# A graph network kernel: block base columns read into registers without the range check

**Trace summary.** The page is one execution under the profiler, slowest core; times in us unless marked ns, Lnnn a source line. Parts: engine busy times, 40 slices in busy tenths (PEclk is TensorE's granted clock), DMA queues, the critical chain, the costliest instruction groups (busy, mean ns, idle before and its releaser), DMA issues.

```text
span 8235.2 us, 195696 instructions
## 1 busy us (share of the span) xinstructions
PE 6107.1 (74%) x30456; PEld 5012.4 (61%) x30456; DVE 3854.5 (47%) x16201; ACT 1747.0 (21%) x5956; POOL 6100.7 (74%) x6414
## 2 busy tenths in 40 slices
PE   5777777777666666666656666666669999999999
PEld 4666666666555555555544444444447888888887
DVE  7777777777633333333333333333334444444444
ACT  5333333333200000000001111111112222222222
POOL 6777777777477777777777777777777777777776
PEclk7555555555555555555555555555555555555555
DMA  4222222222322222222222222222222222222222
GB/s 115 68 68 68 67 68 68 68 68 68 83 66 65 65 65 65 65 65 65 65 62 72 72 72 72 72 72 72 72 69 76 79 79 79 80 79 80 79 79 72
DMA packets 568918, 594.14 MB, mean 72 GB/s; under 512 B 266347, under 2 KB 450713, under 8 KB 567994
## 3 DMA queue, kind: packets, MB, share of 16 engines
q0 software_dynamic: 204544, 419.14, 18.5%
q1 hardware_dynamic: 260218, 119.82, 5.9%
q10 hardware_dynamic: 103232, 47.35, 2.3%
HBM read 524.23 MB, written 61.32 MB: 71 GB/s over the span
## 4 chain that ended last, share of the span: by engine, by line
PE 30%; POOL 25%; issue 19%; SPq 11%; DVE 6%; DMA 5%; DVEq 2%; ACT 1%; POOLq 0%; ACTq 0%
PE bank L1451 30%; POOL ring L1020 25%; SPq L345 7%; DMA ring<-h_table,idx 4%; SPq L341 1%; SPq L1036 1%; SPq L389 1%; DVEq L309 1%; DVE U L562 1%; DVE U L561 1%; DMA idx<-in_src_cols 0%; DMA U<-u_table 0%; DVE U L587 0%; DVE U L585 0%; PE bank L1454 0%
## 5 line engine op out<-in xcount | busy, mean ns | idle before, releaser
L1020 POOL DMA_INDIRECT ring<-h_table,idx x4780 | 4557.1, 953 | 1545.8 <-issue 1431.9
L1451 PE MATMUL bank<-S,ring 128*128 128x32 f32 x12896 | 3076.6, 403 | 453.3 <-DMA ring<-h_table,idx 287.3
L1451 PEld LDWEIGHTS bank<-S,ring 128*128 128x128 f32 x12896 | 2870.9, 328 | 782.0 <-issue 722.2
L1020 POOL DMA_INDIRECT ring<-a_table,idx x1612 | 1532.9, 951 | 513.3 <-issue 512.1
L1350 ACT ACTIVATE U<-U,eps_c 64x1 f32<-64x1 f32 x606 | 178.4, 294 | 3474.3 <-DVE U L842 3216.9
L1451 PE MATMUL bank<-S,CD 64*128 64x128 f32 x3224 | 834.8, 438 | 10.4 <-DMA S<-b_table 8.9
L1451 PE MATMUL bank<-S,ones 128*1 128x32 f32 x3224 | 235.6, 237 | 733.1 <-DMA ring<-h_table,idx 691.7
L1451 PEld LDWEIGHTS bank<-S,CD 64*128 64x128 f32 x3224 | 717.2, 325 | 89.9 <-issue 76.8
L1304 ACT ACTIVATE U<-U 128x139 f32<-128x139 f32 x1612 | 492.7, 307 | 823.9 <-DVE U L562 815.4
L1451 PEld LDWEIGHTS bank<-S,ones 128*1 128x1 f32 x3224 | 173.7, 101 | 776.2 <-issue 776.0
L523 DVE TENSOR_TENSOR S<-iota,dloc 128x128 f32<-128x128 f32 (+1 forms) x1612 | 467.3, 290 | 320.8 <-issue 306.4
(11 more groups left out here) (216 smaller groups left out, 6630.7 us busy)
## 6 DMA issues: line engine op xcount, KB each, us to landing
ring<-h_table SPq DMA_DIRECT2D x5376, 0.5 KB
ring<-h_table,idx POOLq DMA_INDIRECT x4780
ring<-h_table ACTq DMA_DIRECT2D x1792, 0.5 KB
CD<-in_ea_rows SPq DMA_DIRECT2D x403, 64.0 KB
ring<-a_table,idx POOLq DMA_INDIRECT x1612
U<-u_table SPq DMA_DIRECT2D x1209, 8.7 KB
xh_table<-U ACTq DMA_DIRECT2D x202, 64.0 KB
U<-xh_table SPq DMA_DIRECT2D x202, 64.0 KB
```

Of the source, the lines that this page charges most:

```text
L1020: g.indirect_dma_start(out=ring[0:n, c, j, :], out_offset=None, in_=tables[l][:, :], in_offset=bass.IndirectOffsetOnAxis(ap=idx[0:n, p, k: ...
L1451: return nc.tensor.matmul(to, l_, r_, start=start, stop=stop)
```

**Starting point.**

| | us |
|---|---|
| median of 3 runs | 8239.8 (8232.25 to 8240.7) |
| profiled execution, its time | 8237.16 |
| profiled execution, its span | 8235.2 |
| GpSimd busy | 6100.7 (74%) |
| TensorE matmul busy | 6107.1 (74%) |
| VectorE busy | 3854.5 (47%) |
| ScalarE busy | 1747.0 (21%) |
| chain that ended last | PE 30%, POOL 25%, issue 19%, SPq 11%, DVE 6%, DMA 5%, DVEq 2% |

**Computes.**

```python
h = jnp.maximum(_layernorm(x, axis=-1), 0.0)
x = x + _L0_gnn_ref(...)  # attention: softmax over the edges of each destination, then BatchNorm
...
x = x + _L1_gnn_ref(...)  # mean of h[src], times W_neigh, plus h @ W_self + b
...
x = x + _L2_gnn_ref(...)  # sum of h[src] * edge_weight, times W
...
x = x + _L3_gnn_ref(...)  # relu([h[src], h[dst], e] @ W1.T + b1) @ W2.T + b2, summed, then relu, layernorm
```

**Change tried.** Three places that read a base into a register, `window_bases`, `finish_base` and `span_base`, no longer use `value_load`, which also checks at run time that the value lies in its range. They use the form with which the row fetches (`fetch_rows`) already read their indices, told to leave the check out. Which columns are read, when and by which engine stays. The one `value_load` of the flag in `by_mode` stays as it was.

```diff
--- before.py
+++ after.py
@@ -303,10 +303,16 @@
             return (oh_[:, 0:2 * TB * STACK * W].rearrange("p (k j w) -> p k j w", k=2, j=TB),
                     win_.bitcast(bf16)[:, 0:2 * NW * 3 * UC // STACK].rearrange("p (k w f) -> p k w f", k=2, w=NW), STACK)
 
+        def column_at(eng, of, top):
+
+            _, regs = nc.values_load_multi_w_load_instructions(
+                of, engines=(eng.engine,), min_val=0, max_val=top, skip_runtime_bounds_check_because="the bases are clamped where they are made")
+            return regs[0]
+
         def window_bases(eng, n, G):
 
             eng.sem_inc(s_junk["loads"], 1)
-            return [eng.value_load(base_i[0:1, bass.ds(n * TB + g, 1)], min_val=0, max_val=N - 1) for g in range(0, TB, G)]
+            return [column_at(eng, base_i[0:1, bass.ds(n * TB + g, 1)], N - 1) for g in range(0, TB, G)]
 
         def by_mode(eng, run):
 
@@ -386,14 +392,14 @@
             if at is not None:
                 return at
             eng.sem_inc(s_junk["loads"], 1)
-            return eng.value_load(base_w[0:1, bass.ds(k, 1)], min_val=0, max_val=N - FW)
+            return column_at(eng, base_w[0:1, bass.ds(k, 1)], N - FW)
 
         def span_base(eng, j, at):
 
             if at is not None:
                 return at
             eng.sem_inc(s_junk["loads"], 1)
-            return eng.value_load(base_w0[0:1, bass.ds(j, 1)], min_val=0, max_val=N - FW0)
+            return column_at(eng, base_w0[0:1, bass.ds(j, 1)], N - FW0)
 
         def all_spans(one):
             for j in range(FN0_ANY):
```

**Outcome.** Change in run time: +0.18%.

The kernel after took 8252.78 us (median of 18 runs, 8248.35 to 8256.51), the kernel before 8239.15 us in the same runs: a ratio of 1.0018, interval [1.0011, 1.0024], so 13.6 us or 0.18% slower. The profiled execution has a span of 8248.8 us against 8235.2.

The account below looks back on a forecast made before the run. The prediction took GpSimd's row gathers to bound every layer. From a gain of 3 to 28 us, mostly layer 0's, it took 8 us off 8239.8 us, giving 8232 us, range 8207 to 8246 us.

Parts of the forecast that it names:

- what bounds the kernel: All four layers: GpSimd's row gathers, 6392 transfers busy 6089.9 us plus 1944.0 us of issue, in a span of 8235.2 us.
- The change touches none of that: Claim that the change leaves the gathers' transfer and issue times alone and only takes sequencer steps from each base read.
- the term for longer gathers: All layers: transfers kept at 953 or 951 ns, with no lengthening counted in the forecast of 8232 us.
- what a read sheds: Per base read: the 23 ns assert, perhaps the 190 ns register step; on VectorE's line 309 38 us, or 356 us.
- The forecast gain: Whole kernel: 3 to 28 us, taken as 8 us, mainly from VectorE's reads in layer 0's chain of waits.
- the bound of what could be won: Layer 0: the gathers' 41.3 us of waits for TensorE, the most they could win there.
- matmuls for layer 3: Layer 3: the chain of waits was said to be matmuls, with no gain counted.
- The other side: All gathers: SP's loads and fetches issued closer together, 10 ns more per transfer, 64 us, 8304 us; slower by over 0.2%: 0.07.
- The reason given against this way: Mean transfer of 953 ns in layers with SP's row fetches and 951 ns in the one without: no sign of slowing.

**Why the prediction was wrong.**

The prediction was 8232 us, a gain of 8 us, with 8246 us as its upper end. The kernel took 8252.8 us against 8239.2, 13.6 us more. The main cause: without the range check VectorE's 384-column one-hot of layer 0, an operation of 0.55 us with both inputs in SBUF, runs more often at the moment when GpSimd starts a gather, and the gather is held up. Layer 0's 1612 gathers took 981 ns each and not 964, 27.0 us in all, in a layer whose time is set by them. With that operation cut to 128 columns and everything else as in the kernel after (a probe that leaves out two thirds of its columns), the gathers were back at 964 ns and the kernel took 8225.8 us, where a repeat of the kernel after took 8253.1 us on the same chip.

**Right: what bounds the kernel.** The prediction said that the gathers on GpSimd bound it in every layer, with 6089.9 us busy and 1944.0 us of issue in a span of 8235.2. Each layer's time did move with its gathers. From the first gather to the last, layer 0 took 25.3 us more (gathers 27.0 us longer), layer 1 3.3 us more (3.2 longer), layer 2 3.5 us less (3.3 shorter) and layer 3 7.1 us less (7.1 shorter).

**Wrong, and decisive: "The change touches none of that".** The sum took 953 ns per gather as a property of the gather, free of what VectorE does meanwhile, and so put the term for longer gathers at nothing. The trace of before had the evidence. In layer 0 the mean was 964 ns, in layer 1 it was 946 ns, for the same 128 rows. Gathers that had an operation of two SBUF inputs running on VectorE 100 ns after their start took 989 ns, those with an operation that reads PSUM 944 ns. After the change these are 1047 and 944 ns. Counting as a hold-up what a gather takes over 944 ns, the ones under the 384-column one-hot are 7.4 us (55 gathers) before and 37.4 us (183 gathers) after. The question "what do the longer ones of this group have beside them" was not asked.

The Trainium skill, page "SBUF — State Buffer", section "Who interferes with whom", says that a VectorE instruction with two SBUF inputs contends with a GpSimd instruction that reads SBUF, that the port pair they share is an exclusive lock, and that the order of issue decides who blocks. The trace after agrees: a gather, which reads its row numbers `idx` from SBUF, started 0.37 us into the 0.55 us one-hot, with another two-input operation right behind, and took 1.21 us, its neighbours 0.95 and 0.94. The same section infers that a `tensor_tensor`, which the one-hot is, leaves the generation of DMA descriptors alone; here gathers issued on GpSimd were longer under it, and the measurement decides. That the two meet at this port is the page's account; the runs show the delay and that it depends on VectorE's operation.

**Mis-sized: what a read sheds.** I took the 190 ns of FUSED_REGOPS (a register step of the sequencer) as mostly a wait for the loaded value that the first use would pay in its place, and the assert's 23 ns as what surely goes. Both went: from the read to the next instruction of VectorE's sequencer the time fell from 637 to 355 ns, 0.28 us per read. VectorE used it to catch up with the gathers: in layer 0 it waited for a landing 206 times and 251.5 us, where it had been 129 times and 144.3 us.

**The forecast gain hardly came, and the gain that did came by another way.** The prediction took the gathers' waits for TensorE in layer 0, 41.3 us, as the bound of what could be won. They fell to 34.2 us, but the issue time ahead of the gathers rose with it, from 494.9 to 500.2 us, so that the idle time before layer 0's gathers fell by 1.8 us only. Behind layer 0 the kernel after gained 11 us on the kernel before. Of these, 3.7 us are GpSimd's shorter wait for VectorE between layers 0 and 1. The largest part, 7.1 us, is layer 3's gathers, 947 and not 951 ns: a one-hot of 128 columns held back 63 of them for 10.0 us before and 30 for 1.6 us after. The prediction named matmuls for layer 3 and counted nothing there. That the whole change stayed within 0.2%, to which it gave 0.71, is therefore luck: two effects that it did not have went opposite ways.

**The other side was named with the wrong cause.** The prediction's way to a slower kernel was 10 ns more for every gather, from SP's transfers issued closer together, thus 8304 us. Gathers did slow down, but mainly in one layer and by VectorE. With only VectorE's reads unchecked the kernel took 11.6 us more than before; with only SP's and ScalarE's unchecked 4.5 us, which its interval (-3 to +12 us) does not tell from nothing. The reason given against this way was also misread: 953 ns is not the mean of the layers with SP's row fetches but of layers 0 to 2, and layer 0, which has none, is at 964 ns and layers 1 and 2, which have them, at 946 and 950 ns.

**By way of the one-hot, for the most part.** With the long one-hot the removal of the checks lengthened layer 0's gathers by 27.0 us; with the one-hot cut to a third by 3.2 us, or some 7 us if the slower gathers of that profile (2 ns each) are allowed for. In the total, the kernel with the short one-hot took 0.9992 of the time before with the checks and 0.9982 without them, a saving of about 0.1%. It lies behind layer 0, where the gathers again became shorter; in layer 0 the removal still costs. These two ratios come from different chips, each against the kernel before, and their intervals overlap.

**What stays open.** Which pattern of VectorE's operations against gather starts a given stream settles into was not forecast by any reading of mine. Idle sequencer time put in place of the check, 0.16 and 0.24 us behind each read and 0.29 us ahead of it, did not bring back the old time but cost 21.4 to 29.0 us against the kernel before. Issuing the long one-hot 0.2 us earlier, which by the standing pattern should have saved some 20 us, cost 21 us more. In each layer 0's gathers had slowed (982 to 989 ns), but why the checked stream finds a good pattern and these do not is not known. That the long one-hot is the main carrier of the loss is shown. That the check's 0.28 us kept it out of the way by its length alone is borne out by none of these runs, though none put back exactly that time in exactly that place.

**What to carry to other kernels.**

Where a kernel is bound by gathers issued on GpSimd, look at how their duration spreads, and sort the long ones by what VectorE runs when they start; long VectorE operations with both inputs in SBUF are what to shorten. Only shortening was tried here; operations that read PSUM left the gathers at 944 ns, but moving an input there was not tried. Such a kernel can lose by making VectorE's stream faster, since the stream then meets other gather starts, and the outcome can't be read off by sliding one stream over the other. Measure such small savings one engine at a time.

**What the runs showed of the hardware.**

- A gather with a VectorE operation of two SBUF inputs running 100 ns after its start took 1047 ns on average in the kernel after, one with an operation that reads PSUM 944 ns. The delay grows with what is left of the operation: the 384-column one-hot (0.55 us) cost 204 ns per gather met (37.4 us over 183), the same cut to 128 columns (0.28 us) 52 ns (4.0 us over 77). In the kernel after, gathers with less than 0.1 us of the long one-hot left 125 ns after their start were held back by 127 ns (45 of them), those with 0.2 to 0.3 us left by 274 ns (46), those with 0.3 to 0.4 us left by 335 ns (39). The 11 gathers at whose start it was only just beginning were held back by 12 ns. One-hots that began over 0.2 us after a gather's start cost it nothing (-1 to 2 ns).
- The instruction fetches fell by half for 5% fewer instructions: the queue of kind instruction moved (packets, MB, share), before and after:

```profile
q14 instruction: 892, 7.31, 0.3%
```

```profile
q14 instruction: 469, 3.84, 0.1%
```

It goes with VectorE's stream (889 packets with only VectorE checked, 472 with only VectorE unchecked, 888 with three increments behind each read, 600 with two) and not with the time: the kernels with 888 and 892 packets are among the slowest and the fastest. Why it halves was not tried.
